# Input norms one group ahead, weights loaded a stage ahead, output stored by group, in a two-block transformer kernel

## The chip, the cores and the metric

The kernel runs on one core of one Trainium2 chip. The metric is the device time of one execution in microseconds; the time before is 2711.97 us, the median of 3 runs (2709.02 to 2723.57).

## The reference

Four layers follow each other, each as `x = x + layernorm(layer(layernorm(x)))`, on x of 4 x 1024 tokens with 256 channels in float32:

```python
x = x + _layernorm(_L0_attn_ref(_layernorm(x), Wq, Wk, Wv, Wo, bo))      # linear attention, 16 heads, elu+1
x = x + _layernorm(_L0_ffn_ref(_layernorm(x), w_gate, w_up, w_down))      # silu(gate)*up, int32 weights / 127, 256->768->256
x = x + _layernorm(_L1_attn_ref(_layernorm(x), Wqkv, bqkv, Wd, bd))       # rotary, causal softmax, triangular solve
x = x + _layernorm(_L1_ffn_ref(_layernorm(x), router, w1, w2, s_up, s_down, s_gate))  # 8 experts, top 2, one shared
```

The third layer rotates a quarter of each 16-wide head of q and k, forms the causal softmax P, and solves (I - strict lower part of P) A = diag(P) v for each head, before its output projection.

## The kernel before

All of x stays in SBUF as `x_sb`: 32 tiles of 128 tokens, worked on in 8 groups of 4 tiles (`GROUPS`, `GT`). Each stage is a function with one instruction stream per engine, written out by hand; engines meet only at semaphores. Between stages all engines join (the end of an `nc.Block`, L1917's and others' "PEq" waits in the trace), so a stage starts when the slowest engine of the last one is done. In the order of time:

1. `linear_attention_layer` (L89). SP loads x, constants and weights at the start and then has nothing to do. It runs from 0 to about 338 us.
2. `gated_ffn_layer` (L543), to about 624 us. SP loads the three int32 weights in this stage (L570, L571); DVE waits for all three (L613), casts them in place (L615, L616), and PE starts its projections after the casts (L671).
3. `rotary_projection` (L701), to about 862 us. Per tile, PE projects q, k and v (L896, `project`), DVE adds biases (L799 to L803, `biases`), POOL rotates (L763 to L773, `rotate`), PE turns q and k (L906, `turn_qk`), and ACT and DVE split the turned values into three bf16 parts (`high` L855, `parts_of` L808 and L813, `mid` L859, `low` L818). SP stores the parts of a group to DRAM (L739). Per group, the input norm is made: `inputs` (`norm_measure`, L518 to L525, on DVE), `norm_power` (L531, on POOL), `norm` (`norm_apply`, L538, on DVE); PE turns the normed tiles (L887, `turn`) and ACT copies them to `xT` (L850, `turned`), which the projections of the next group read. ACT's copy stands in its stream behind `mid` of the third tile. In group 5 ACT also issues 24 loads of keys (L697) from the stored parts of groups 0 to 3.
4. `softmax_and_solve` (L1029), to about 2072 us. The change does not touch it.
5. `output_projection` (L1498), to about 2134 us. SP reloads x from DRAM (L1525).
6. `moe_layer` (L1603), to about 2705 us. SP issues 19 weight loads at its start (L1642); PE waits for the first five before the router (L1863) and for the rest before the third expert (L1848). POOL adds a group's normed output to x (L1660) and counts `x_added`, which starts at 1.
7. `store_layer` (L1868): SP stores x to `out_x` in four transfers of 1 MB (L1876) and waits for them.

In the rotary stage DVE's order in a group is: `biases(0)`, `biases(1)`, `parts_of(0)`, `inputs(next group)`, `biases(2)`, `parts_of(1)`, `low(0)`, `norm(next group)`, `biases(3)`, and the rest. POOL's is `rotate` of tiles 0, 1, 2, then `norm_power`, then `rotate(3)`. PE's is `project(0)`, `project(1)`, `turn_qk(0)`, `project(2)`, `turn_qk(1)`, `turn(next group)`, `project(3)`, `turn_qk(2)`, `turn_qk(3)`; it then waits for `xT`.

Of the kernel before, what the change touches and what calls it, by code (L numbers as in the profile page):

```python
# [10 lines left out]
I32 = mybir.dt.int32  # L11
# [77 lines left out]
def linear_attention_layer(nc, x_sb, const, wq, wk, wv, wo, bo, x_dram):  # L89
# [4 lines left out]
    with nc.cleanup_on_exit(), ExitStack() as ctx:  # L94
# [48 lines left out]
        with nc.Block() as blk:  # L143
            @blk.sync
            def _(sp):
# [13 lines left out]
                for b in range(1, BATCH):  # L159
                    load_x(b * TPB, (b + 1) * TPB, x_loaded[b + 1])  # L160

# [381 lines left out]
def gated_ffn_layer(nc, x_sb, const, w_gate, w_up, w_down):  # L543


    with nc.cleanup_on_exit(), ExitStack() as ctx:
        sb, ps, sem = scope(nc, ctx, "ffn")
        wi_gu = sb("wi_gu", [P, 2, KC, HID], I32)
        wi_d = sb("wi_d", [P, MC, C], I32)
# [12 lines left out]
        m = {n: sem(n) for n in ("w_loaded", "w_cast", "normed", "x_turned", "xT_ready", "gate_done",  # L562
# [3 lines left out]
        with nc.Block() as blk:  # L566
            @blk.sync
            def _(sp):
                for n, w in enumerate((w_gate, w_up)):
                    sp.dma_start(wi_gu[:, n], w.rearrange("(k p) n -> p k n", p=P)).then_inc(m["w_loaded"], 16)  # L570
                sp.dma_start(wi_d[:], w_down.rearrange("(k p) n -> p k n", p=P)).then_inc(m["w_loaded"], 16)  # L571

# [15 lines left out]
            def _(dve):  # L588
# [24 lines left out]
                dve.wait_ge(m["w_loaded"], 48)  # L613
# [87 lines left out]
def rotary_projection(nc, x_sb, x_rest, const, w_qkv, b_qkv, parts, v_sb, qk_own, k_all, k_loaded, ones_in):  # L701
# [3 lines left out]
    with nc.cleanup_on_exit(), ExitStack() as ctx:  # L705
# [24 lines left out]
        with nc.Block() as blk:  # L730
# [17 lines left out]
            def _(pool):  # L748
# [36 lines left out]
            def _(dve):  # L785
# [50 lines left out]

                dve.wait_ge(m["w_loaded"], 32)
# [3 lines left out]
                inputs(0)  # L841
                norm(0)
# [39 lines left out]
            def _(pe):  # L882
# [35 lines left out]

                pe.wait_ge(m["w_loaded"], 32)
                turn(0)  # L920
# [577 lines left out]
def output_projection(nc, x_sb, x_rest, const, w_out, b_out, a_sb):  # L1498

    with nc.cleanup_on_exit(), ExitStack() as ctx:  # L1500
# [15 lines left out]
        with nc.Block() as blk:  # L1516
            @blk.sync
            def _(sp):
                sp.dma_start(w[:], w_out.rearrange("(k p) n -> p k n", p=P)).then_inc(m["w_loaded"], 16)
                sp.dma_start(bias[:], b_out).then_inc(m["w_loaded"], 16)  # L1520
                for g in range(GROUPS):
# [3 lines left out]
                    sp.dma_start(x_sb[:, tiles, :], x_rest[:, tiles, :]).then_inc(x_loaded[g % 2], 16)  # L1525

# [411 lines left out]
```

## Time and profile before

| | before |
|---|---|
| timed runs, us | 2711.97 (2709.02 to 2723.57) |
| profiled execution: time / span, us | 2721.11 / 2719.3 |
| busy: PE, DVE, ACT, POOL | 2134.6 (78%), 1413.2 (52%), 1017.1 (37%), 861.3 (32%) |
| TensorE clock granted, mean | 0.799 of full speed |
| stages 1 to 6 and the store, us | 338.3, 285.7, 238.0, 1210.0, 62.0, 571.0, 14.3 |
| PE busy in them, us | 280.9, 260.5, 129.4, 871.2, 40.9, 551.8, 0 |
| TensorE clock in them | 0.98, 0.96, 0.78, 0.63, 0.80, 0.98, 0.50 |
| last transfers: out_x, 4 x 1 MB | 4.6 / 8.4 / 11.2 us from issue to landing (min / median / max) |

Times in a row of the timeline are the start and the length in us; what stands in brackets is how long the engine sat idle before it and what ended that. "xN" is a count of merged instructions. PE and PEld are TensorE's multiplications and weight loads; DVE is VectorE, ACT ScalarE, POOL GpSimd, SP SyncE; a name with q is the queue or sequencer of the engine. PEclk is the granted TensorE clock, where 1.00 is 2.4 GHz and 0.50 is 1.2 GHz.

### The profile page before, as it was taken

The page shows a single profiled execution, that of the slowest core. Times are in us where ns is not written, and L with a number is a line of the kernel's source. Part 1 is how long each engine was busy: PE and PEld are TensorE (multiplying, and loading weights), DVE is VectorE, ACT ScalarE, POOL GpSimd, SP SyncE. Part 2 cuts the span into 40 slices and gives each one's busy share as a digit, 9 for nine tenths or more (in the row PEclk, how much of TensorE's full clock was granted, in tenths as well). Part 3 has the DMA queues.
Part 4 walks back from the last instruction along what each step waited for, and adds up shares of the span by engine and source line. Part 5 has one row for each costly group of instructions (what it writes and reads, how often), then busy time and mean ns, then how long its engine had stood idle before and what let it go on. Part 6 is the DMA issues. An engine that isn't in the chain of part 4 may idle for free. (4 is left out here: it accounts for less than half of the span.)

```text
span 2719.3 us, 51138 instructions
## 1 busy us (share of the span) xinstructions
PE 2134.6 (78%) x20792; PEld 1389.7 (51%) x20792; DVE 1413.2 (52%) x2978; ACT 1017.1 (37%) x1954; POOL 861.3 (32%) x1440
## 2 busy tenths in 40 slices
PE   6998789995644367887875467788887699999996
PEld 4666545553423245554544344554466466666664
DVE  5777633324545376667642476666744433333332
ACT  2222111111212446667754456667762122222220
POOL 2444401113322455434431556434432200000000
PEclk9999989997877555666776556666777799999998
DMA  2000010002276200010136110000002200000001
GB/s 85 2 1 1 1 35 0 0 0 105 68 111 104 20 14 14 14 14 2 14 50 69 14 14 14 14 14 2 2 3 69 74 0 1 0 0 0 0 0 62
DMA packets 92505, 68.59 MB, mean 25 GB/s; under 512 B 56483, under 2 KB 83619, under 8 KB 92163
## 3 DMA queue, kind: packets, MB, share of 16 engines
q1 hardware_dynamic: 88736, 59.08, 11.0%
q10 hardware_dynamic: 3555, 6.49, 1.7%
q8 instruction: 155, 2.54, 0.4%
q14 instruction: 59, 0.48, 0.1%
HBM read 43.99 MB, written 20.97 MB: 24 GB/s over the span
## 5 line engine op out<-in xcount | busy, mean ns | idle before, releaser
L1318 ACT ACTIVATE att_ps_s<-att_ps_s,att_neg_max 128x256 f32<-128x256 f32 (+7 forms) x512 | 365.8, 720 | 251.1 <-DVE att_neg_max L1189 250.6
L1387 PE MATMUL att_ps_s<-k_all,att_q_blk 96*128 96x512 bf16 (+3 forms) x768 | 302.3, 493 | 109.2 <-ACT att_ps_s L1318 86.2
L1189 DVE TENSOR_REDUCE att_neg_max<-att_ps_s 128x1 f32<-128x640 f32 (+7 forms) x352 | 346.1, 1026 | 60.0 <-PE att_ps_s L1390 57.5
L1175 POOL TENSOR_TENSOR att_outer<-att_leaf,att_inverse 128x31 f32<-128x31 f32 (+15 forms) x496 | 252.5, 509 | 280.0 <-DVE att_leaf L1226 242.3
L1179 POOL TENSOR_TENSOR att_inverse<-att_inverse,att_outer 128x31 f32<-128x31 f32 (+15 forms) x496 | 268.2, 541 | 38.9
L1841 PE MATMUL moe_ps_y<-moe_w,moe_hT 128*128 128x256 f32 x1152 | 262.1, 381 | 3.1 <-DVE moe_hT L1728 3.1
L1739 DVE SCALAR_TENSOR_TENSOR moe_acc<-moe_ps_y,moe_comb,moe_acc 128x256 f32<-128x256 f32 x256 | 106.2, 477 | 288.4 <-PE moe_ps_y L1841 288.4
L1841 PEld LDWEIGHTS moe_ps_y<-moe_w,moe_hT 128*128 128x128 f32 x1152 | 219.3, 191 | 64.7 <-issue 32.5
L1825 PE MATMUL moe_ps_h<-moe_xT,moe_w 128*128 128x512 f32 x512 | 233.0, 598 | 0.0
L1343 ACT ACTIVATE att_probs<-att_ps_s 128x1024 f32<-128x1024 f32 x168 | 170.9, 1026 | 147.0 <-PE att_ps_p L1428 86.8
L1415 PE MATMUL att_ps_s<-att_q_blk,k_all 99*128 99x128 bf16 x1792 | 176.5, 263 | 36.8 <-issue 11.9
L1783 ACT ACTIVATE moe_hT<-moe_ps_h 128x512 f32<-128x512 f32 x128 | 69.5, 594 | 354.1 <-PE moe_ps_h L1825 288.6
L1387 PEld LDWEIGHTS att_ps_s<-k_all,att_q_blk 96*128 96x128 bf16 x768 | 74.8, 123 | 214.1 <-ACT att_ps_s L1318 155.0
L1428 PE MATMUL att_ps_p<-att_probs,a_sb 128*16 128x128 f32 x2688 | 136.9, 335 | 58.6 <-DVE att_u_T L1240 40.3
L1415 PEld LDWEIGHTS att_ps_s<-att_q_blk,k_all 99*128 99x128 bf16 x1792 | 138.1, 119 | 79.5 <-issue 41.5
L1390 PE MATMUL att_ps_s<-att_bias_b,att_eye_b 128*128 128x128 bf16 x512 | 150.0, 304 | 0.0
L1825 PEld LDWEIGHTS moe_ps_h<-moe_xT,moe_w 128*128 128x128 f32 x512 | 97.1, 192 | 96.2 <-issue 93.7
L531 POOL TENSOR_TENSOR moe_ln_out_rstd<-moe_ln_out_var,const 128x4 f32<-128x4 f32 x8 | 8.1, 1009 | 424.1 <-DVE moe_ln_out_var L525 424.1
L1279 DVE COPY a_sb<-att_ps_g 32x128 f32<-32x128 f32 x256 | 73.4, 287 | 131.1 <-PE att_ps_g L1462 128.4
L1226 DVE STREAM_TRANSPOSE att_leaf<-x_sb 32x1024 f32<-32x1024 f32 x64 | 122.7, 1917 | 0.7
L1167 POOL MEMSET att_inverse<- 128x1024 f32 x16 | 15.3, 958 | 338.4 <-DVE att_inverse_T L1232 328.6
L1428 PEld LDWEIGHTS att_ps_p<-att_probs,a_sb 128*16 128x16 f32 x2688 | 70.0, 110 | 91.5 <-issue 62.5
(216 smaller groups left out, 3604.1 us busy)
## 6 DMA issues: line engine op xcount, KB each, us to landing
qk_parts<-rot_stage SPq DMA_DIRECT2D x8, 1536.0 KB, 5.9
att_q_blk<-qk_parts SPq DMA_DIRECT2D x192, 64.0 KB, 4.0
k_all<-qk_parts ACTq DMA_DIRECT2D x24, 256.0 KB, 22.6
k_all<-qk_parts SPq DMA_DIRECT2D x24, 256.0 KB, 11.4
x_rest<-x_sb SPq DMA_DIRECT2D x1, 4096.0 KB, 18.5
x_sb<-x_rest SPq DMA_DIRECT2D x8, 512.0 KB, 4.5
moe_w<-in_L_ffn_w SPq DMA_DIRECT2D x16, 256.0 KB, 5.0
out_x<-x_sb SPq DMA_DIRECT2D x4, 1024.0 KB, 8.4
```

The lines of the kernel that those rows point to most:

```text
L1175: pool.tensor_tensor(t, leaf[:, k + 1:LEAF, k].unsqueeze(2).broadcast_to([P, below, w]), inverse[:, k, 0:w].unsqueeze(1).broadcast_to([P, ...
L1179: pool.tensor_tensor(inverse[:, k + 1:LEAF, 0:w], inverse[:, k + 1:LEAF, 0:w], t, ALU.add).then_inc(m["leaf_step"], 1)
L1189: dve.tensor_reduce(neg_max[:, t.p % 2, t.a:t.a + n], room(t).rearrange("p (n w) -> p n w", n=n)[:, :, 0:W], AX, ALU.max, negate=True).the ...
L1226: last = dve.transpose(leaf[r].rearrange("p i j -> p (i j)"), own_T[p % 2][r, :, r].rearrange("p h i -> p i h"))
L1318: last = act.activation(out, out, ACT.Exp, bias=neg_max[:, t.p % 2, h:h + 1], accum_out=total[:, t.p % 2, h:h + 1])
L1343: act.activation(probs[:, PAST[t] % 2], room(t), ACT.Exp).then_inc(m["expd"], 1)
L1387: mm = pe.matmul(out[:, c:c + w], q_blk[0:KROWS, p % 3, h, :], k_all[0:KROWS, h, c:c + w], start=True, stop=not own)
L1390: mm = pe.matmul(out[:, W - P:W], eye_b[:], bias_b[:], start=False, stop=True)
L1415: mm = pe.matmul(room(t)[:, at:at + P], k_all[:, h0 + x, (j0 + y) * P:(j0 + y + 1) * P], q_blk[:, t.p % 3, h0 + x, :], start=True, stop=True)
L1428: mm = pe.matmul(slot_of(t.p, h0 + x), a_of(t.p, j0 + y, h0 + x), probs[:, PAST[past] % 2, at:at + P], start=(j0 + y == 0 and (h0 + x) % 8 ...
L1825: mm = pe.matmul(ps_h[:, e % 2, k2, :], w, xT[:, b, k, :], start=(k == 0), stop=(k == KC - 1))
L1841: mm = pe.matmul(ps_y[:, i, :], hT[:, e % 2, k, i * P:(i + 1) * P], w_2[:, e, k, :], start=(k == 0), stop=(k == KC - 1))
```

## The change

In the rotary stage DVE measures the next group's input (`inputs(g + 1)`) ahead of the first tile's biases and applies the norm behind the second tile's; POOL takes its power ahead of the first rotation; at the stage's start the first norm and the first turn go ahead of the waits for the weights. SP loads the weights of stage 2 at the end of its stream in stage 1, and those of stage 6 at the end of its stream in stage 5, into tensors that live across the stages. In stage 6 SP stores each group when it is added; `store_layer` is gone.

```diff
@@ rotary_projection, POOL
                     for i in range(GT):
                         n = g * GT + i
+                        if i == 0 and not last:
+                            norm_power(ln_in, pool, g + 1)
                         rotate(n, b, i)
-                        if i == 2 and not last:
-                            norm_power(ln_in, pool, g + 1)
@@ rotary_projection, DVE
                         n = g * GT + i
+                        if i == 0 and not last:
+                            inputs(g + 1)
                         biases(n, b, pair, i)
+                        if i == 1 and not last:
+                            norm(g + 1)
                         if i:
                             parts_of(n - 1, b, pair, i - 1)
                         if i > 1:
                             low(n - 2, b, i - 2)
-                        if i == 1 and not last:
-                            inputs(g + 1)
-                        if i == 2 and not last:
-                            norm(g + 1)
...
+                inputs(0)
+                norm(0)
                 dve.wait_ge(m["w_loaded"], 32)
                 dve.tensor_scalar(bias[:, 0:C], bias[:, 0:C], HD ** -0.5, None, ALU.mult
                                   ).then_inc(m["bias_scaled"], 1)
                 dve.wait_ge(m["bias_scaled"], 1)
-                inputs(0)
-                norm(0)
@@ rotary_projection, PE
+                turn(0)
                 pe.wait_ge(m["w_loaded"], 32)
-                turn(0)
@@ linear_attention_layer, SP (and the same at the end of SP in output_projection)
                 for b in range(1, BATCH):
                     load_x(b * TPB, (b + 1) * TPB, x_loaded[b + 1])
+                load_next(sp)
@@ gated_ffn_layer: the SP block with its three loads is gone
-                dve.wait_ge(m["w_loaded"], 48)
+                dve.wait_ge(w_loaded, 48)
@@ moe_layer, SP: the 19 loads are gone
+                for g in range(GROUPS):
+                    tiles, b = slice(g * GT, (g + 1) * GT), g * GT // TPB
+                    sp.wait_ge(m["x_added"], g + 2)
+                    sp.dma_start(out[b].rearrange("(t p) c -> p t c", p=P)[:, g * GT % TPB:g * GT % TPB + GT],
+                                 x_sb[:, tiles, :]).then_inc(m["stored"], 16)
+                sp.wait_ge(m["stored"], 16 * GROUPS)
@@ moe_layer, PE
-                        if first and e == 2:
-                            pe.wait_ge(m["w_rest_loaded"], 16 * (2 * NE - 2))
...
-                pe.wait_ge(m["w_loaded"], 16 * 5)
+                pe.wait_ge(w_loaded, 16 * (2 * NE + 3))
@@ new functions, called through load_next
+def load_ffn(eng, io, wi_gu, wi_d, loaded):
+    for n, name in enumerate(("L0_ffn_w_gate", "L0_ffn_w_up")):
+        eng.dma_start(wi_gu[:, n], io[name].rearrange("(k p) n -> p k n", p=P)).then_inc(loaded, 16)
+    eng.dma_start(wi_d[:], io["L0_ffn_w_down"].rearrange("(k p) n -> p k n", p=P)).then_inc(loaded, 16)
+def load_moe(eng, io, weights, loaded):      # the same 19 transfers as before, on one semaphore
...
```

## Rows read from the trace of the kernel before

**Rows 1.** Waits between 636 and 868 us: total us, times, longest

```profile
PE rot_ps_T L887 <- DVE rot_x_norm L538: 85.0, 8, 26.9
...
PE rot_ps_r L906 <- POOL rot_qk L769: 15.8, 8, 2.0
```

**Rows 2.** PE timeline, a steady group of the rotary stage (group 2)

```profile
691.80 1.98 PE L896 MATMUL rot_ps_qk<-rot_w,rot_xT 128*128 128x512 f32 x4 [0.65 <-ACT rot_xT L850]
...
707.05 1.97 PE L887 MATMUL rot_ps_T<-const,rot_x_norm 128*128 128x128 f32 x8 [6.31 <-DVE rot_x_norm L538]
708.81 2.59 PE L896 MATMUL rot_ps_qk<-rot_w,rot_xT 128*128 128x512 f32 x4
...
715.99 1.98 PE L896 MATMUL rot_ps_qk<-rot_w,rot_xT 128*128 128x512 f32 x4 [0.66 <-ACT rot_xT L850]
```

**Rows 3.** PE timeline, eight transposes of the second stage behind busy projections

```profile
366.65 1.04 PE L646 MATMUL ffn_ps_T<-const,ffn_x_norm 128*128 128x128 f32 x8
```

**Rows 4.** DVE timeline, the same steady group of the rotary stage

```profile
693.73 0.69 DVE L818 TENSOR_TENSOR rot_stage<-rot_rest,rot_stage 128x512 bf16<-128x512 f32 x1 [0.69 <-ACT rot_stage L859]
694.68 0.42 DVE L799 SCALAR_TENSOR_TENSOR rot_qk<-rot_ps_qk,rot_bias 128x256 f32<-128x256 f32 x1 [0.26 <-PE rot_ps_v L896]
...
699.19 1.40 DVE L518 BATCH_NORM_STATS2 rot_ln_in_stats<-x_sb 128x6 f32<-128x256 f32 x4
...
701.03 0.17 DVE L525 TENSOR_SCALAR rot_ln_in_var<-rot_ln_in_mv 128x4 f32<-128x4 f32 x1
...
712.30 0.42 DVE L799 SCALAR_TENSOR_TENSOR rot_qk<-rot_ps_qk,rot_bias 128x256 f32<-128x256 f32 x1 [5.31 <-PE rot_ps_v L896]
```

**Rows 5.** POOL timeline, the same group

```profile
695.52 0.46 POOL L763 TENSOR_TENSOR rot_rot<-rot_qk,const 128x128 f32<-128x128 f32 x1 [3.95 <-DVE rot_qk L801]
...
704.56 1.01 POOL L531 TENSOR_TENSOR rot_ln_in_rstd<-rot_ln_in_var,const 128x4 f32<-128x4 f32 x1
```

**Rows 6.** Timeline, the start of the rotary stage and its first group

```profile
624.29 0.37 SPq L733 DMA_DIRECT2D rot_w<-in_L_attn_Wqkv  x1
...
631.08 0.29 DVE L838 TENSOR_SCALAR rot_bias<-rot_bias 128x256 f32<-128x256 f32 x1 [10.04 <-DMA rot_bias<-in_L_attn_bqkv]
631.41 1.41 DVE L518 BATCH_NORM_STATS2 rot_ln_in_stats<-x_sb 128x6 f32<-128x256 f32 x4
...
639.20 3.78 PE L896 MATMUL rot_ps_qk<-rot_w,rot_xT 128*128 128x512 f32 x4 [1.16 <-ACT rot_xT L850]
...
659.26 3.46 PE L896 MATMUL rot_ps_qk<-rot_w,rot_xT 128*128 128x512 f32 x4
```

**Rows 7.** Groups 4, 5: us; PE, PEld, DVE, ACT, POOL busy; PEclk; DMA share; GB/s

```profile
740.03:766.54 26.51, 17.57 (x56) 10.68 (x56) 14.77 (x38) 5.69 (x11) 10.19 (x21) 0.81 0.18 59
766.54:811.42 44.88, 15.38 (x56) 9.59 (x56) 14.87 (x38) 5.59 (x11) 10.19 (x21) 0.70 1.02 154
```

**Rows 8.** ACT timeline, group 5: first cast behind the key loads

```profile
793.27 0.59 ACT L855 CAST rot_stage<-rot_ps_r 128x512 bf16<-128x512 f32 x1 [24.83 <-issue]
```

**Rows 9.** Timeline, the start of the second stage

```profile
345.66 1.07 ACT L624 COPY ffn_xT<-ffn_ps_T 128x512 f32<-128x512 f32 x2 [14.97 <-PE ffn_ps_T L646]
...
347.70 1.83 DVE L615 CAST ffn_wi_gu<-ffn_wi_gu 128x1536 f32<-128x1536 int32 x2 [4.11 <-DMA ffn_wi_d<-in_L_ffn_w_down]
...
350.46 3.78 PE L658 MATMUL ffn_ps_gate<-ffn_xT,ffn_wi_gu 128*128 128x512 f32 x4 [4.83 <-DVE ffn_wi_d L616]
```

**Rows 10.** Timeline, the start of the sixth stage: first matmul on its weights

```profile
2142.64 3.55 PE L1812 MATMUL moe_ps_T<-moe_w_r,moe_xT 128*128 128x9 f32 x16 [1.25 <-ACT moe_xT L1768]
```

**Rows 11.** Timeline, the end of the kernel

```profile
2702.00 2.34 POOL L1660 TENSOR_TENSOR x_sb<-x_sb,moe_z 128x1024 f32<-128x1024 f32 x1 [1.57 <-DVE moe_z L538]
...
2705.24 5.66 SPq L1876 DMA_DIRECT2D out_x<-x_sb  x4
```

**Rows 12.** DMA issues: KB each, median us from issue to landing

```profile
x_sb<-x_rest SPq DMA_DIRECT2D x8, 512.0 KB, 4.5
```

**Rows 13.** DVE timeline, four norm applications of the first stage beside POOL's adds

```profile
334.57 2.19 DVE L312 TENSOR_SCALAR lin_z<-lin_y,lin_mv_out,lin_rs_out 128x256 f32<-128x256 f32 x4 [1.15 <-POOL lin_rs_out L177]
```

More of the change, by code:

```diff
@@ L561, in gated_ffn_layer @@
         ln_out = group_norm(sb, sem, "ln_out", EPS / (SCALE * SCALE), const)
-        m = {n: sem(n) for n in ("w_loaded", "w_cast", "normed", "x_turned", "xT_ready", "gate_done",
+        m = {n: sem(n) for n in ("w_cast", "normed", "x_turned", "xT_ready", "gate_done",
                                    "up_done", "gate_grown", "h_ready", "y_done", "y_normed", "x_added")}
@@ L566, in gated_ffn_layer @@
         with nc.Block() as blk:
[L567 to L571, printed above, removed]
             @blk.gpsimd
@@ L1631, in moe_layer @@
         ln_out = group_norm(sb, sem, "ln_out", EPS, const)
-        m = {n: sem(n) for n in ("w_loaded", "w_rest_loaded", "normed", "x_turned", "xT_ready", "routed", "logits_out",
+        m = {n: sem(n) for n in ("stored", "normed", "x_turned", "xT_ready", "routed", "logits_out",
                                    "topped", "r_grown", "router_step", "comb_ready", "h_done", "h_ready",
@@ L1640, in _ @@
             def _(sp):
-                def load(dst, src, loaded="w_rest_loaded"):
-                    sp.dma_start(dst, src).then_inc(m[loaded], 16)
-                load(w_r[:], router.rearrange("(k p) n -> p k n", p=P), "w_loaded")
-                for e in range(NE):
-                    loaded = "w_loaded" if e < 2 else "w_rest_loaded"
-                    load(w_1[:, e], w1[e].rearrange("(k p) n -> p k n", p=P), loaded)
-                    load(w_2[:, e], w2[e].rearrange("(k p) n -> p k n", p=P), loaded)
-                load(w_s[:], s_up.rearrange("(k p) n -> p k n", p=P))
-                load(w_2[:, NE], s_down.rearrange("(k p) n -> p k n", p=P))
+                for g in range(GROUPS):
[4 more added lines that the diff above has]
+                sp.wait_ge(m["stored"], 16 * GROUPS)
             @blk.gpsimd
@@ L1862, in _ @@
                 turn(0)
-                pe.wait_ge(m["w_loaded"], 16 * 5)
+                pe.wait_ge(w_loaded, 16 * (2 * NE + 3))
                 route(0, 0)
                 run_steps(pe, GROUPS, step)
-def store_layer(nc, x_sb, out):
-    with ExitStack() as ctx:
-        stored = ctx.enter_context(nc.semaphore("stored"))
-        with nc.Block() as blk:
-            @blk.sync
-            def _(sp):
-                for b in range(BATCH):
-                    sp.dma_start(out[b].rearrange("(t p) c -> p t c", p=P),
-                                 x_sb[:, b * TPB:(b + 1) * TPB, :]).then_inc(stored, 16)
-                sp.wait_ge(stored, 16 * BATCH)
+def load_ffn(eng, io, wi_gu, wi_d, loaded):
[3 more added lines that the diff above has]
+def load_moe(eng, io, weights, loaded):
+    w_r, w_1, w_2, w_s = weights
+    eng.dma_start(w_r[:], io["router"].rearrange("(k p) n -> p k n", p=P)).then_inc(loaded, 16)
+    for e in range(NE):
+        eng.dma_start(w_1[:, e], io["L1_ffn_w1"][e].rearrange("(k p) n -> p k n", p=P)).then_inc(loaded, 16)
+        eng.dma_start(w_2[:, e], io["L1_ffn_w2"][e].rearrange("(k p) n -> p k n", p=P)).then_inc(loaded, 16)
+    eng.dma_start(w_s[:], io["L1_ffn_shared_gate_up"].rearrange("(k p) n -> p k n", p=P)).then_inc(loaded, 16)
+    eng.dma_start(w_2[:, NE], io["L1_ffn_shared_down"].rearrange("(k p) n -> p k n", p=P)).then_inc(loaded, 16)
 def build(nc, io, out, spans, n_const):
@@ L1901, in build @@
                 softmax_and_solve(nc, x_sb, const, parts, a_sb, qk_own, k_all, k_loaded, ones_in)
-            output_projection(nc, x_sb, x_rest, const, io["L1_attn_Wd"], io["L1_attn_bd"], a_sb)
-        moe_layer(nc, x_sb, const, io["router"], io["L1_ffn_w1"], io["L1_ffn_w2"],
-                  io["L1_ffn_shared_gate_up"], io["L1_ffn_shared_down"])
-        store_layer(nc, x_sb, out)
+            weights = [mid.enter_context(nc.sbuf_tensor(f"moe_w{n}", shape, F32)) for n, shape in enumerate(
+                ([P, KC, NC_R], [P, NE, KC, C], [P, NE + 1, KC, C], [P, KC, 2 * C]))]
+            output_projection(nc, x_sb, x_rest, const, io["L1_attn_Wd"], io["L1_attn_bd"], a_sb,
+                              lambda eng: load_moe(eng, io, weights, moe_loaded))
+            moe_layer(nc, x_sb, const, weights, moe_loaded, out)
 _TURNED = ["L0_attn_Wq", "L0_attn_Wk", "L0_attn_Wv", "L0_attn_Wo", "L0_ffn_w_gate", "L0_ffn_w_up", "L0_ffn_w_down",
```

27 lines of the change are left out of this document (14 added, 13 removed).

## The prediction

> **What bounds the kernel now.** I read the profile in four steps. The table by stage first: no engine is full over the whole span, so each stage has its own limit. Stage 4, untouched, takes 1210 us. Stages 2 and 6 are PE's (260.5 of 285.7 us, 551.8 of 571.0), so nothing inside them can gain and only their edges can. The rotary stage is nobody's: 238.0 us with PE busy 129.4, DVE 118.8, POOL 82.6 and the clock at 0.78. Second, the waits of that stage: PE waited 85.0 us in 8 waits for DVE's normed input [rows 1]. The timeline splits this: 20.2 at the stage's start, 26.9 in group 5, and 6.3 in each of the six others. Third, one steady group, 24.2 us from first projection to first projection [rows 2]: PE stands 6.31 us before it may turn the next group, then does the eight transposes in 1.97 us at half clock, where eight transposes behind busy projections take 1.04 [rows 3], and then a projection in 2.59 us instead of 1.98 to 1.88. The cause is order: DVE measures the input only at 699.19 and POOL takes its power at 704.56, behind the rotation of the third tile [rows 4, 5]. Fourth, the edges: both early stages stand for a DMA before their first DVE or PE work [rows 6, 9], and 14.3 us of stores hang at the end with no engine at work [rows 11].
>
> **The steady group of the rotary stage.** Taken away: the wait of 6.31; 0.93 on the transposes (1.97 to 1.04); about 0.7 on the following projection (2.59 to 1.88). What is late next: DVE ends the last `low` of the old group at 694.42 (693.73 + 0.69) and starts the biases of the first tile at 694.68 [rows 4]. Now the measure stands between. It takes 2.01 from the start of its statistics to the end of the variance (699.19 to 701.20), so the biases start some 1.7 later, at 696.4. POOL takes the power (1.01) as soon as the variance is there, at 696.5, and begins the rotation at 697.55, against 695.52 before [rows 5]. PE's turn of the first tile is thus 2.0 us late, and all of PE's queue stands behind it (`project(2)`, `turn_qk(1)`, the turn of the next group, `project(3)`). The norm itself is ready at about 699.9 and PE asks for it at 702.6, so that wait is gone. The other end of the group keeps its length: from the biases of the last tile (712.30) to the next group's first projection (715.99) it is 3.69 us [rows 4, 2], because ACT copies `xT` only behind `mid` of the third tile, which waits for DVE behind `project(3)`. Sum for group 2: 6.31 + 0.93 + 0.71 - 2.0 = 5.95, a period of 18.2. That is above DVE's work in a group (14.8, as in [rows 7]) and PE's, so neither becomes the bound.
>
> **The other groups.** The cold projection is 2.88 in group 1 and 2.44 in group 3, so these save 6.2 and 5.8. In group 0 the new measure runs before PE's first projection is even done, so the 2.0 are not paid; its projection took 3.46 [rows 6]: 6.37 + 0.93 + 1.58 = 8.9. Group 4 (26.5 us [rows 7]) began cold by 1.7 us; that hides most of the delay: 6.3 + 0.9 + 1.3 - 0.3 = 8.2. Group 5 (44.9 us [rows 7]) is held by ACT, which issues 24 key loads and takes up its casts only at 793.27 [rows 8]. This stays. But while ACT issues, DVE can now make the norm and PE the turn and the last projection. After ACT is back: 1.2 us to the biases of the third tile, 2.8 to those of the fourth (one reduce, two subtractions and three biases lie between them), 3.69 to the next group, 7.7 in all where 18.15 passed (793.27 to 811.42): 10.4 saved. Group 6 then starts with PE cold from that block; in group 0, also cold, the turn of the first tile came 8.3 us after the group's start and not 7.3, so I take 5.9 - 1.0 = 4.9. Group 7 has no next norm: 0. Together 8.9 + 6.2 + 5.95 + 5.8 + 8.2 + 10.4 + 4.9 = 50.4 us.
> Bounds of the 2.0: it cannot be under 0, as nothing ahead of PE's turn becomes earlier; and if POOL and DVE disturb each other it grows. Four norm applications beside POOL's adds took 2.19 us [rows 13], against 1.38 alone in this stage. The new norm stands beside POOL's rotation. DVE has 0.4 us and POOL 0.8 us to spare there before PE needs the second rotation, so at most 0.8 per group, 4.8 over six, could be lost; I take 0, for the slack covers most of it.
> The Trainium skill (SBUF — State Buffer, "Who interferes with whom") goes further: DVE's two-input operations in SBUF and GpSimd take an exclusive lock, and the loser stands still. By that rule the sum would be those 4.8 us smaller, and [rows 13] agree with it in kind.
>
> **Start of the rotary stage.** DVE stood for the DMA of the bias until 631.08 and began the statistics at 631.41; the first projection came 7.79 later, at 639.20 [rows 6]. Now it measures as soon as the stage opens (SP's first issue was at 624.29 [rows 6], and DVE starts within 0.1 of SP in the second stage), at about 624.35, which gives 632.1 for the projection. The weights and the bias are there at 631.0, so they are not late. Saved: 7.1. The cover is thin, 1.1 us; with a DMA slower by two it is 6.
>
> **Start of stage 2.** DVE waited 4.11 for the weights, then cast for 2.7 us; PE began at 350.46 [rows 9]. With the weights long there the casts follow the norm at 343.6 and end at 346.4; ACT's copy ends at 346.73 and decides, so PE begins at 346.8. Saved: 3.6. SP has issued its last x load by 10.8 us, when the three extra transfers (2.3 MB) enter behind them; SP has nothing else to do for 327 us, and x is ahead of them in the queue. Cost 0, at worst the 2 us of a late x tile.
>
> **Start of stage 6.** The first matmul on weights waited for ACT's `xT` and not for a DMA [rows 10], and PE ran on through the third expert. Moving 19 loads gives 0 there. In stage 5 they are issued behind the last reload of x, near 2090, some 10 us of SP's time, and have 44 us until the stage ends; DVE, with a steady 5.9 us per group, sets that stage. Cost 0. The removed PE wait ended with no idle time: 0.
>
> **The end.** POOL's last add ends at 2704.34 and the span at 2719.3; the four stores are issued from 2705.24 on [rows 11]. Now seven groups are stored under PE's work, one per 68 us, and one of 512 KB is left. A transfer of that size takes 4.5 from issue to landing in the other direction [rows 12]; the lowest of the four 1 MB stores was 4.6. So it lands at 2704.4 + 4.5 = 2708.9, plus 0.9 for the join that stood before the store and 0.4 after it: 2710.2. Saved 9.1. Bounds: 2.7 (256 KB) and 8.4 (median of the 1 MB stores) give 10.9 and 5.2.
> By the Trainium skill (DMA: Bandwidth & Descriptors, "Anatomy of one DMA — SWDGE (gpsimd) path") a transfer, though one of GpSimd's queue, costs 2.0 us and its bytes at 436 GB/s, an estimate of 3.2 us here and 1.3 us more saved; the reload's 4.5 speaks against it.
>
> **Sum.** 3.6 + 7.1 + 50.4 + 0 + 9.1 = 70.2 us. From the profiled execution's 2721.1 this leaves 2650.9. That execution is 9.1 above the median of the timed runs, within their spread (to 2723.6); against the median the sum gives 2711.97 - 70.2 = 2641.8. I predict 2642.
>
> **Rivals.**
> *The wait comes back as a cold clock* (0.15). PE keeps two gaps in a group, 2.0 before the first turn and about 3 before the next group. Before, a gap of this size twice preceded a cold start (groups 4 and 7) and five times did not. If it does every time, the first projection takes 5.3 instead of 2.7 us, of which the new delay of DVE hides some: up to 2.4 more per group, over six groups 14: 2656.
> *The queues of group 5* (0.08). The key loads fill the DMA engines (share 1.02 in group 5 [rows 7]), by the windows until about 822, and the parts of group 5 must be stored behind them before ACT may start on group 7. That store was issued at 814; it is now issued 10 us after ACT's return instead of 21, and is needed 33 after it. By the full engines it lands at 31. If it lands 5 to 10 late, or the key loads themselves take longer, group 5's gain is gone: 2652.
> *The clock stays up* (0.06). With 4 us less idle time in a group the cold starts of groups 6 and 7 go too, and half of the 2.0 hides: +1.0, +1.7, +5: 2634.
> *Slower than before* (0.01). The measure ahead of the first biases makes every group run at half clock throughout: four projections of 5.3, four turns of 1.0, one of 2.0 and gaps of 5 are 32 us, above 24.2. Over seven groups that costs 55 against 20 gained at the edges: 2747. It decides from a period of 27 us. Against it: even in the slow group 4, with longer gaps, 0.81 of full clock was granted [rows 7].
> The forecast itself, a gain of 62 to 78, has 0.70.
>
> **Numbers.** Range: 2624 to 2668. It holds the forecast, the cold clock and the queues with the spread of the runs (a few us each way); the low end is the clock that stays up with the shortest store. A change of 0.5% (13.6 us) is about what can be told from none. All cases but the last, and those where nearly all of group time comes back (0.02), are faster: 0.97, same 0.02, slower 0.01.
>
> **What would show it.** In the profile after: PE's wait for `rot_x_norm` down from 85.0 to some 14 us, all at the stage's start; a steady period of 18.2 with a wait of about 2 for POOL's rotation ahead of `turn_qk(0)`; the transposes x8 in 1.04; the rotary stage at about 180 us (238.0 - 57.5); ACT's block of 25 us still there; PE's first projection in stage 2 some 3.6 earlier; no SP loads in stage 6; a last store of 512 KB. The prediction is wrong if the period stays above 20, if `xT` comes later than 3.7 behind the biases of the last tile, or if the first norm still waits for a DMA.

## The result and the profile after

The changed kernel takes 2645.12 us (median of 4 runs, 2639.01 to 2648.81) against 2713.8 of the kernel before (4 runs), a ratio of 0.9734 with a 95% interval of 0.9717 to 0.9752. The forecast was 2642 with a range of 2624 to 2668. In what follows, a projection is called warm when the granted clock was 1.00 in it and cold when it was at the lower level for most of it: 0.56 in the one at 683.15 below, against 1.00 in the one at 665.04.

PE's waits between 560 and 820 us in the changed kernel (total us, times, longest):

```profile
PE rot_ps_r L899 <- POOL rot_qk L762: 36.1, 13, 16.0
PE rot_ps_T L880 <- DVE rot_x_norm L539: 13.1, 1, 13.1
PE rot_ps_qk L889 <- ACT rot_xT L843: 5.2, 8, 1.3
```

The wait for the norm, 85.0 us in 8 times [rows 1], is one wait of 13.1, at the start of the stage. POOL's rotation is now what PE waits for; 16.0 of its 36.1 is the block of ACT's key loads, which before reached PE as a late norm and now reaches it as a late rotation.

PE's timeline over a steady group (group 2) of the changed kernel:

```profile
665.04 1.98 PE L889 MATMUL rot_ps_qk<-rot_w,rot_xT 128*128 128x512 f32 x4 [0.65 <-ACT rot_xT L843]
...
672.30 0.66 PE L899 MATMUL rot_ps_r<-const,rot_qk 128*128 128x128 f32 x4 [1.83 <-POOL rot_qk L762]
...
675.81 1.04 PE L880 MATMUL rot_ps_T<-const,rot_x_norm 128*128 128x128 f32 x8
...
681.85 0.66 PE L899 MATMUL rot_ps_r<-const,rot_qk 128*128 128x128 f32 x4 [1.98 <-POOL rot_qk L762]
683.15 3.44 PE L889 MATMUL rot_ps_qk<-rot_w,rot_xT 128*128 128x512 f32 x4 [0.65 <-ACT rot_xT L843]
```

Against [rows 2]: the period is 683.15 - 665.04 = 18.11 us and was 24.19; the eight transposes take 1.04 and follow without idle time where 6.31 stood; a new wait of 1.83 for POOL stands ahead of the first tile's turn; and the next group starts cold, with a projection of 3.44 instead of 1.98. DVE in the same group, then the same place of the next one:

```profile
667.58 1.40 DVE L519 BATCH_NORM_STATS2 rot_ln_in_stats<-x_sb 128x6 f32<-128x256 f32 x4
669.53 0.42 DVE L792 SCALAR_TENSOR_TENSOR rot_qk<-rot_ps_qk,rot_bias 128x256 f32<-128x256 f32 x1
...
671.53 2.14 DVE L539 TENSOR_SCALAR rot_x_norm<-x_sb,rot_ln_in_mv,rot_ln_in_rstd 128x256 f32<-128x256 f32 x4
...
687.74 0.42 DVE L792 SCALAR_TENSOR_TENSOR rot_qk<-rot_ps_qk,rot_bias 128x256 f32<-128x256 f32 x1
```

The measure stands ahead of the first biases, as in the diff. These begin 4.49 us behind the group's first projection when it is warm (669.53 - 665.04) and 4.59 when it is cold (687.74 - 683.15): the measure and not PE decides when they start. The margin is small: PE's first tile is projected 2.85 us behind the group's start when warm and 4.54 when cold (687.69), so this cold start used the margin of 1.6 us up. That is the reading on which the cold clock turns, below.

ACT's block, the start of the second stage, the head of the rotary stage and the end of the kernel:

```profile
720.49 25.45 ACTq L690 DMA_DIRECT2D k_all<-qk_parts  x24
745.98 0.59 ACT L848 CAST rot_stage<-rot_ps_r 128x512 bf16<-128x512 f32 x1 [24.88 <-issue]
...
346.77 1.07 ACT L617 COPY ffn_xT<-ffn_ps_T 128x512 f32<-128x512 f32 x2 [14.96 <-PE ffn_ps_T L639]
347.99 3.75 PE L651 MATMUL ffn_ps_gate<-ffn_xT,wi_gu 128*128 128x512 f32 x4 [1.25 <-ACT ffn_xT L617]
...
621.66 0.37 SPq L726 DMA_DIRECT2D rot_w<-in_L_attn_Wqkv  x1
...
629.52 3.35 PE L889 MATMUL rot_ps_qk<-rot_w,rot_xT 128*128 128x512 f32 x4 [1.25 <-ACT rot_xT L843]
...
2630.96 2.34 POOL L1647 TENSOR_TENSOR x_sb<-x_sb,moe_z 128x1024 f32<-128x1024 f32 x1 [1.57 <-DVE moe_z L539]
2633.33 0.37 SPq L1635 DMA_DIRECT2D out_x<-x_sb  x1
```

The block is as long as before, 24.88 against 24.83 [rows 8]. In the second stage PE waits for ACT and no longer for a cast behind a DMA [rows 9]. The rotary stage's first projection starts 7.86 us after SP's first issue, before 14.91 [rows 6]. At the end one store of 512 KB hangs behind the last add; four of 1 MB did [rows 11].

The stages of the changed kernel as windows, in order (us, PE, PEld, DVE, ACT and POOL busy, granted clock, DMA share, GB/s):

```profile
0.00:340.17 340.17, 280.18 (x2488) 195.82 (x2488) 242.13 (x528) 89.48 (x225) 143.16 (x183) 0.98 0.08 25
340.17:621.66 281.49, 260.37 (x832) 153.36 (x832) 91.54 (x259) 37.79 (x65) 35.05 (x24) 0.97 0.00 0
621.66:798.80 177.14, 120.92 (x448) 73.24 (x448) 120.47 (x297) 45.24 (x80) 83.61 (x169) 0.85 0.58 139
798.80:2002.03 1203.23, 859.67 (x14848) 555.15 (x14848) 710.24 (x1150) 719.65 (x1377) 538.33 (x1024) 0.65 0.15 18
2002.03:2063.81 61.78, 40.82 (x192) 34.76 (x192) 36.49 (x112) 16.25 (x24) 26.99 (x16) 0.80 0.48 156
2063.81:2633.30 569.49, 551.74 (x1984) 364.94 (x1984) 213.61 (x632) 107.85 (x183) 35.04 (x24) 0.98 0.02 7
2633.30:2637.20 3.90, 0.00 (x0) 0.00 (x0) 0.00 (x0) 0.00 (x0) 0.00 (x1) 0.50 0.40 134
```

With boundaries drawn alike in each trace (the first statistics of a stage on DVE, SP's first load of the rotary stage, ACT's table load of the fourth, SP's first load of the fifth, the end of POOL's last add), the lengths in us are:

| kernel | 1 | 2 | rotary | 4 | 5 | 6 | end | span |
|---|---|---|---|---|---|---|---|---|
| before | 339.1 | 285.2 | 237.8 | 1210.9 | 61.9 | 569.5 | 15.0 | 2719.3 |
| changed | 340.2 | 281.5 | 177.1 | 1203.2 | 61.8 | 569.5 | 3.9 | 2637.2 |
| e1 | 335.9 | 285.4 | 184.5 | 1209.6 | 61.9 | 569.6 | 14.9 | 2661.9 |
| e2 | 339.1 | 281.7 | 228.7 | 1206.4 | 61.9 | 569.6 | 3.9 | 2691.2 |
| e3 | 337.7 | 281.8 | 170.8 | 1216.7 | 61.8 | 569.5 | 3.9 | 2642.1 |
| e4 | 338.5 | 281.5 | 176.9 | 1213.6 | 61.8 | 569.6 | 4.0 | 2645.7 |
| e5 | 340.0 | 281.7 | 160.8 | 1209.4 | 61.9 | 569.6 | 3.9 | 2627.2 |
| e6 | 339.2 | 281.4 | 181.2 | 1212.6 | 61.9 | 569.5 | 3.9 | 2649.7 |
| e7 | 337.9 | 280.8 | 156.0 | 1209.8 | 61.9 | 569.6 | 4.0 | 2619.9 |
| e8 | 336.1 | 281.8 | 177.7 | 1209.8 | 61.8 | 569.5 | 14.7 | 2651.4 |
| e9 | 335.9 | 282.0 | 163.7 | 1206.8 | 61.9 | 569.6 | 3.9 | 2623.7 |
| e10 | 337.0 | 281.7 | 150.6 | 1213.3 | 61.6 | 571.0 | 3.9 | 2619.1 |
| e11 | 338.6 | 281.5 | 181.0 | 1206.1 | 61.9 | 569.6 | 3.9 | 2642.4 |
| e12 | 339.0 | 281.7 | 148.2 | 1212.2 | 61.7 | 569.4 | 3.9 | 2616.1 |

Between the first two rows lie 82.1 us, but 68.7 between the medians. 7.7 of the 82.1 is stage 4, which no edit touches, and which takes 1203 to 1217 us over these fourteen traces; 1.1 the other way is stage 1. DVE, ACT and POOL are equally busy in it each time; PE is busy 859.7 us at a granted clock of 0.65 in the shortest and 877.2 at 0.63 in the longest. So a term of a few us is read from its own stage, and the medians say only the sum.

### The profile page after: what moved, and what is told of

It reads as the page before. It is cut to its first block and busy times, and to the rows that moved or that the text cites. A ratio compares the mean times of both kernels' runs of the same rounds, so it can differ in the third digit from the quotient of the medians.

```text
span 2637.2 us, 51130 instructions
## 1 busy us (share of the span) xinstructions
PE 2113.7 (80%) x20792; PEld 1377.3 (52%) x20792; DVE 1414.5 (54%) x2978; ACT 1016.3 (39%) x1954; POOL 862.2 (33%) x1440
## 5 line engine op out<-in xcount | busy, mean ns | idle before, releaser
L1812 PE MATMUL moe_ps_h<-moe_xT,moe_w 128*128 128x512 f32 x576 | 261.7, 598 | 0.0
L1812 PEld LDWEIGHTS moe_ps_h<-moe_xT,moe_w 128*128 128x128 f32 x576 | 109.2, 192 | 108.1 <-issue 105.2
L1421 PEld LDWEIGHTS att_ps_p<-att_probs,a_sb 128*16 128x16 f32 x2688 | 68.7, 108 | 90.1 <-issue 61.2
```

The lines of the kernel that those rows point to most:

```text
L1421: mm = pe.matmul(slot_of(t.p, h0 + x), a_of(t.p, j0 + y, h0 + x), probs[:, PAST[past] % 2, at:at + P], start=(j0 + y == 0 and (h0 + x) % 8 ...
L1812: mm = pe.matmul(ps_h[:, e % 2, k2, :], w, xT[:, b, k, :], start=(k == 0), stop=(k == KC - 1))
```

## The experiments

Each ran beside the kernel before on the same chip (e1 to e4 in one series, e5 to e8 in a second, e9 to e12 in a third). Before took 2720.81, 2715.89 and 2718.11 us there.

**e1, the order alone.** The kernel before, with the changed order in DVE's and POOL's loops of the rotary stage; loads and stores as before.

```diff
+                        if i == 0 and not last:
+                            norm_power(ln_in, pool, g + 1)
                         rotate(n, b, i)
-                        if i == 2 and not last:
-                            norm_power(ln_in, pool, g + 1)
...
+                        if i == 0 and not last:
+                            inputs(g + 1)
                         biases(n, b, pair, i)
+                        if i == 1 and not last:
+                            norm(g + 1)
...
-                        if i == 1 and not last:
-                            inputs(g + 1)
-                        if i == 2 and not last:
-                            norm(g + 1)
```

> The kernel before with one edit alone: in the rotary stage's loop the measure, the power and the norm of the next group stand where the change puts them; the first norm, the loads and the stores stay as before. My theory (the norm's place in the queues of DVE and POOL made PE's wait of 6.3 us a group): the eight groups, from the first projection of group 0 to that of group 7, take 142 to 145 us as in the changed kernel (142.8) and not 196.3 as before; the total is 50 to 54 us below before, ratio 0.980 to 0.982. Rival (the norm is ready earlier only because the stage's head and the loads moved too): the groups stay above 180 us and the total gains under 20 us.

2665.33 us, ratio 0.9807 [0.9779, 0.9835]; the rotary stage 184.5. The groups, from first projection to first projection, took 143.6 us.

**e2, the edges alone.** The changed kernel with the order of before (the diff of e1, backwards).

> The changed kernel with the rotary loop's order of before: only the edges are changed (first norm ahead of the weights, loads a stage ahead, stores by group). My theory: the edges give 3.7 (start of stage 2) + 7.1 (head of the rotary stage) + 11 (stores) = 22 us, so the ratio to before is 0.990 to 0.994, and the groups take 194 to 198 us. Rival (the edges only hide each other, or the extra transfers in stage 1 cost it 1 us or more): under 15 us, ratio above 0.9945.

2698.44 us, ratio 0.9934 [0.9912, 0.9956]; the groups took 196.0 us. e4 is the changed kernel again in the same series.

> The changed kernel unaltered, on the chip of the other three. Both theories: ratio 0.972 to 0.975. It shows how far the untouched fourth stage, 1210.9 us in the profiled execution before and 1203.2 in the one after, differs from run to run: if that 7.7 us belongs to the change it is 1203 again, and 1211 in the kernel with the loop's order alone; if it is spread, it lies anywhere between 1200 and 1213 in all four.

2645.52 us, 0.9725 [0.9695, 0.9754]. PE's waits in the rotary stage of e1, then of e2:

```profile
PE rot_ps_T L887 <- DVE rot_x_norm L538: 20.0, 1, 20.0
```

```profile
PE rot_ps_T L880 <- DVE rot_x_norm L539: 77.7, 8, 26.8
```

e1 keeps the one long wait at the head and loses the other seven; e2 does the reverse (85.0 - 77.7 = 7.3, the head). The order gives 55.5 us, the edges 22.4, together 77.9, where both at once give 75.3: they add up, within the spread of the runs. e1's sixth stage, with its loads still inside, takes 569.6, as in every other kernel, so moving those 19 loads is worth nothing.

e1 also has a cold start that is not free. Its second group came in cold through its first projection and into the second one, and took 19.02 us (653.71 to 672.73), where the groups behind it took 18.02 or 18.03:

```profile
653.71 3.78 PE L896 MATMUL rot_ps_qk<-rot_w,rot_xT 128*128 128x512 f32 x4 [0.63 <-ACT rot_xT L850]
...
658.99 2.25 PE L896 MATMUL rot_ps_qk<-rot_w,rot_xT 128*128 128x512 f32 x4
...
672.73 3.19 PE L896 MATMUL rot_ps_qk<-rot_w,rot_xT 128*128 128x512 f32 x4 [0.66 <-ACT rot_xT L850]
```

**e3, the measure behind the first biases.** The changed kernel; DVE measures behind `biases` of the first tile, POOL takes the power behind its `rotate`.

```diff
+                        rotate(n, b, i)
                         if i == 0 and not last:
                             norm_power(ln_in, pool, g + 1)
-                        rotate(n, b, i)
...
+                        biases(n, b, pair, i)
                         if i == 0 and not last:
                             inputs(g + 1)
-                        biases(n, b, pair, i)
```

> The changed kernel with the measure one step later: DVE takes it behind the biases of the first tile, POOL takes the power behind the rotation of the first tile; the norm stays behind the biases of the second tile. My theory (the changed order costs 2.0 us at the turn of the first tile, because the biases stand behind the measure and the rotation behind the power): PE's wait ahead of the first turn goes, the steady period falls from 18.05 to 16.5 to 17.2, and the rotary stage from 177.1 to 169 to 173 us; ratio 0.970 to 0.973. Rival (the period is set by the chain at the group's end, or the norm is now too late for PE's turn): the period stays within 0.4 of 18.05 or the wait for the norm comes back, and the stage stays at 176 us or more.

2643.6 us, 0.9726 [0.9699, 0.9753]; the rotary stage 170.8. Two first projections of e3, one warm, one cold:

```profile
645.54 1.98 PE L889 MATMUL rot_ps_qk<-rot_w,rot_xT 128*128 128x512 f32 x4 [0.65 <-ACT rot_xT L843]
...
662.15 3.16 PE L889 MATMUL rot_ps_qk<-rot_w,rot_xT 128*128 128x512 f32 x4 [0.45 <-ACT rot_xT L843]
```

The group that starts warm takes 16.61 us (645.54 to 662.15), the one that starts cold 17.81 (662.15 to 679.96). The delay that the measure puts on PE is thus real (18.11 - 16.61 = 1.5), and with it goes the cover of the cold start, which now costs 1.2. The stage is 6.3 shorter than in the changed kernel: three warm groups saved 1.42 each and the last one 1.67, but two cold ones only 0.30 and 0.84, the group with ACT's block nothing, and the first took 0.72 more: the measure had not been in the way there, and now is. The total cannot be told from e4's, stage 4 having taken 1216.7 in e3's trace.

**e5, the keys from SP.** ACT's 24 key loads of group 5 move to SP's queue, six behind the store of each of groups 2 to 5.

```diff
-                    if g == GROUPS // 2 + 1:
-                        for c in range(4):
-                            load_keys(act, k_all, k_source(parts), 0, c, k_loaded[c])
...
+                    if 2 <= g <= 5:
+                        stored = g // 2
+                        sp.wait_ge(parts_stored[0], 16 * (stored + 1))
+                        sp.wait_ge(parts_stored[1], 16 * (stored + 1))
+                        load_keys(sp, k_all, k_source(parts), 0, g - 2, k_loaded[g - 2])
```

> The changed kernel with the 24 key loads of group 5 taken off ACT's queue and issued by SP, six each behind the stores of groups 2 to 5. My theory (group 5 lasts 34.5 us because ACT stands 25 us in the issue of the loads, while nobody needs the keys before stage 4): group 5 falls to 18 to 19 us, the rotary stage from 177.1 to 159 to 163 us, the total to about 2629, ratio 0.965 to 0.969. Rival (the loads fill the DMA engines wherever they are issued, and the stores of the parts behind them in SP's queue then hold ACT in the later groups): groups 5 to 7 stay 8 us or more above 18, or stage 4 starts later on its first q loads, and the stage stays above 168 us.

2629.3 us, 0.9666 [0.9634, 0.9699]; the stage 160.8, 16.3 less. SP's queue in e5:

```profile
687.27 7.37 SPq L690 DMA_DIRECT2D k_all<-qk_parts  x6
704.82 0.38 SPq L732 DMA_DIRECT2D qk_parts<-rot_stage  x1
705.30 7.51 SPq L690 DMA_DIRECT2D k_all<-qk_parts  x6
```

Group 5 takes 18.12 us instead of 34.52. What stood on ACT was the issuing, and it is harmless on a queue that nothing waits behind. An issue has no price of its own, though. The key loads held SP for 7.37 / 6 = 1.23 us each and ACT for 25.45 / 24 = 1.06 on average, but single ones on ACT took 0.37 to 3.56 us in the kernel before. Stores show the same: the four to `out_x` that follow each other in the kernel before took 0.38 to 3.14, the eight of the changed kernel, each alone in the queue, 0.37 or 0.38. In ns, min/median/max, the key loads before, then the stores before and changed:

```profile
L697 ACTq DMA_DIRECT2D k_all<-qk_parts x24: 366/668/3556, 767.8 to 792.0; - x24
```

```profile
L1876 SPq DMA_DIRECT2D out_x<-x_sb x4: 384/998/3137, 2705.2 to 2707.8; - x4
```

```profile
L1635 SPq DMA_DIRECT2D out_x<-x_sb x8: 372/372/384, 2168.5 to 2633.3; - x8
```

In the changed kernel's block the first 15 key loads were issued in 9.35 us and the last nine took 16.1, with the DMA engines full (share 1.06 or more from 724 us on). The rows fit an issue that must wait when enough is in flight ahead of it; what it waits for was not tried.

**e6, the early copy.** ACT copies the next group's `xT` ahead of `high` and `mid` of the third tile. The question is whether its late copy, which makes the 3.69 us between the last tile's biases and the next group, sets the period.

```diff
+                        if i == GT - 2 and not last:
+                            turned(g + 1, 1 - b)
                         high(n, b, i)
                         mid(n, b, i)
-                        if i == GT - 2 and not last:
-                            turned(g + 1, 1 - b)
```

> The changed kernel with ACT's copy of xT ahead of the first cast of the third tile instead of behind its second. My theory of the changed loop: PE waits at the group's end for ACT (0.65 us), but the period is made by a chain through DVE: biases of the last tile, last low, measure, biases of the first tile, rotation, PE's turn. The early copy lets PE start the next group 0.8 us sooner and it waits as much longer at the first turn, so the period stays 18.0 and the stage 176 to 178 us. Rival (ACT's copy sets the period, as my prediction had it with its 3.69 us at the group's end): 0.8 us less in each of seven groups or more, the stage at 171.5 or below.

2644.96 us, 0.9725 [0.9696, 0.9754]; the stage 181.2, 4 longer, which neither side expected. PE in e6:

```profile
666.04 0.66 PE L899 MATMUL rot_ps_r<-const,rot_qk 128*128 128x128 f32 x4 [1.98 <-POOL rot_qk L762]
666.53 1.88 PE L889 MATMUL rot_ps_qk<-rot_w,rot_xT 128*128 128x512 f32 x4
...
674.61 0.66 PE L899 MATMUL rot_ps_r<-const,rot_qk 128*128 128x128 f32 x4 [2.75 <-POOL rot_qk L762]
675.10 3.15 PE L889 MATMUL rot_ps_qk<-rot_w,rot_xT 128*128 128x512 f32 x4
...
685.85 0.66 PE L899 MATMUL rot_ps_r<-const,rot_qk 128*128 128x128 f32 x4 [1.98 <-POOL rot_qk L762]
```

The group starts without a wait, and the first tile's turn still comes 8.57 us behind the last turn of the group before (674.61 - 666.04), as in the changed kernel (672.30 - 663.73): DVE's measure and POOL's power set that stretch, so what PE gained it stands for, 2.75 instead of 1.83. And the clock now falls there, onto the third projection, which nothing covers: 685.85 - 666.04 = 19.81. The next group had no cold projection and took 18.12 (685.85 to 703.97). A cold start that costs nothing at a group's start (changed kernel) costs 1.7 us behind the first turn. That the early copy gained nothing where the clock held (18.12) answers the question: ACT's copy does not set the period.

**e7, e3, e5 and e6 together.**

> The changed kernel with all three: measure behind the first biases, keys from SP, ACT's copy first. My theory: the gains of the first two add up and the early copy now gives a little, as DVE no longer measures ahead of the first biases: a steady period of 15.8 to 16.6, the stage at 146 to 153 us, ratio 0.960 to 0.965. Rival (with shorter groups the stores of 1.5 MB and the keys of 1.5 MB a group fill the DMA engines, and ACT waits for the store of two groups before): periods of 18 or more in groups 4 to 7 and the stage above 157 us.

2621.79 us, 0.9646 [0.9614, 0.9677]; the stage 156.0, longer than the 146 to 153 expected. Its groups take 17.38 to 17.39 us from transposes to transposes, five of them with a cold first projection, and the warm one among them 16.25.

**e8, the stores in one go** at the end, 4 of 1 MB behind the last add (one run, no interval); all else as changed.

```diff
-                for g in range(GROUPS):
...
+                sp.wait_ge(m["x_added"], GROUPS + 1)
+                for b in range(BATCH):
+                    sp.dma_start(out[b].rearrange("(t p) c -> p t c", p=P),
+                                 x_sb[:, b * TPB:(b + 1) * TPB, :]).then_inc(m["stored"], 16)
```

> The changed kernel with the output stored in four transfers of 1 MB when the last group is added, within the last stage. My theory (the 15.0 us of before were the landing of 4 MB, and the 3.9 of after is one 512 KB transfer of 2.9 us and the join): 13.5 to 14.5 us from POOL's last add to the end, 0.9 below before for the join that is now behind. Rival (a good part of the 15.0 was the separate stage): under 12 us.

The end takes 14.7 us instead of 3.9, just outside the 13.5 to 14.5 expected, and all else stays: the stores alone are the end's gain, to 0.3 of what before had.

**e9, e3 and e5 without the early copy.**

> The changed kernel with the keys loaded from SP and the measure behind the first biases, without the early copy of e7. Theory: the early copy is worth nothing, the other two add up: stage three 177.1 - 16.3 (e5) - 6.3 (e3) = 154.5 us (153 to 157), about e7's 156.0; a group takes 16.6 us from a warm start and 17.8 from a cold one; median 2620 to 2627. Rival: the early copy is part of e7's gain (e7's groups from a warm start took 16.26, not 16.6): stage three 157 to 160 and a median 2 us or more over e7's.

2625.8 us, 0.9656 [0.9633, 0.968]; the stage 163.7. Both were missed: the theory by 9 us, and the rival's stage by 4, though its median came (4 us over e7's). Five of the groups started cold, and they took 18.30 or 19.25 us, not the 17.8 of e3. PE in e9:

```profile
660.68 3.78 PE L891 MATMUL rot_ps_qk<-rot_w,rot_xT 128*128 128x512 f32 x4 [0.58 <-ACT rot_xT L848]
665.96 2.23 PE L891 MATMUL rot_ps_qk<-rot_w,rot_xT 128*128 128x512 f32 x4
679.93 3.45 PE L891 MATMUL rot_ps_qk<-rot_w,rot_xT 128*128 128x512 f32 x4 [0.65 <-ACT rot_xT L848]
```

The first group there is cold into its second projection (19.25 in all), the other comes back within the first (18.30). The price of a cold start without cover ran from 1.1 (e7: 17.38 against 16.25) over 1.2 (e3) and 1.7 (e6) to 2.6 here.

**e10, e9 with a filler.** While PE waits for POOL's rotation ahead of a group's last turn, it runs six matmuls into PSUM that nobody reads.

```diff
+                def fill(out, b, i):
+                    for _ in range(6):
+                        pe.matmul(out, xT[:, b, 0, i * P:(i + 1) * P], w[:, 0, 0:C],
+                                  start=True, stop=True)
...
+                    pe.wait_ge(m["v_biased"], g * GT + GT - 1)
+                    fill(ps_v[:, 0, C:2 * C], b, GT - 1)
                     turn_qk(g * GT + GT - 1, GT - 1)
```

> e9, and PE runs six idle projections of 128x256 (into PSUM that nobody reads) while it waits for POOL ahead of the last transposes of each group, a wait of 1.98 us. Theory: it is this idle time that costs the clock at a group's start, and the cold start costs 1.2 us a group where the measure no longer covers it (17.81 against 16.61 in e3): now nearly all groups start warm, 16.6 us each, stage three 149 to 153 us and 3 to 6 us under e9's; the first projection of a group 1.88 to 2.0 us. Rival: the clock falls whatever PE does there, or the filler holds up the transposes: the stage as in e9 or longer, first projections over 2.9 us in half of the groups.

2618.48 us, 0.9631 [0.9609, 0.9652]; the stage 150.6, as expected, but 13.1 less than e9's and not 3 to 6, since e9's cold starts had cost more than thought. PE in e10, then the window 640 to 730 of e9 and of e10:

```profile
674.47 2.76 PE L897 MATMUL rot_ps_v<-rot_w,rot_xT 128*128 128x256 f32 x12
677.06 0.60 PE L906 MATMUL rot_ps_r<-const,rot_qk 128*128 128x128 f32 x4
677.92 1.98 PE L891 MATMUL rot_ps_qk<-rot_w,rot_xT 128*128 128x512 f32 x4 [0.26 <-ACT rot_xT L848]
```

```profile
640.00:730.00 90.00, 76.14 (x276) 45.24 (x275) 73.79 (x184) 27.21 (x49) 50.08 (x102) 0.89 0.59 129
```

```profile
640.00:730.00 90.00, 87.06 (x371) 58.23 (x370) 81.46 (x196) 31.72 (x57) 55.38 (x112) 1.00 0.67 138
```

The wait of 1.98 is filled, the clock is 1.00 of full speed instead of 0.89, every group starts warm and takes 16.62 us. The filler holds up the last turn by 0.45 (3.03 behind the turn before it, against 2.58), which ACT's copy hides. So it was the idle time that cost the clock.

**e11, e6 with the filler** in both of PE's waits of a group; **e12, e7 with the filler** as in e10.

> e6 (the changed kernel with ACT's copy of the next group ahead), and the same idle projections in PE's two waits of a group: ahead of its first and of its last transposes of q and k (2.75 and 1.98 us in e6). Theory: e6 lost to the clock alone: its groups with a cold third projection took 19.81, the one without 18.12, so with the clock kept up all take 18.1, stage three 172 to 177 us instead of 181.2. Rival: the early copy costs something else: stage three stays at 179 to 183.

> e7 (keys from SP, measure behind the first biases, early copy) with the idle projections ahead of the last transposes of each group. Theory: a group from a cold start took 17.38 in e7 and the one from a warm start 16.26; with all warm the stage takes 156.0 - 6 x 1.13 = 149 us (147 to 151), 1 to 3 us under e10's since the early copy is worth 0.35 a group from a warm start; median 2613 to 2620. Rival (the clock falls anyway, or it is bound elsewhere): stage three 155 to 157 as in e7.

e11: 2648.07 us, 0.9746 [0.9717, 0.9776]; the stage 181.0 and not 172 to 177. The groups did what the theory said, 18.13 us each, all warm; from the second group's transposes to the seventh's it took 90.65 us against e6's 97.36. But PE had no idle time left in these groups, and elsewhere the filler, two times about 2.6 us a group, is longer than the wait that it stands in. Around the key block (35.6 us from transposes to transposes, e6 32.4), in the last group (23.7 from its transposes to its last turn, e6 20.9) and in the first (15.9 to the second transposes, e6 15.0) it cost 3.2, 2.8 and 0.9: the 6.7 is given back. The number fell to the rival, its cause did not.
e12: 2618.54 us, 0.9637 [0.9613, 0.966] (one of its four executions took 8225 us, as none else did, for a reason that nothing here shows; the interval leaves it out); the stage 148.2, groups of 16.26 us. The 2.4 us of stage that the early copy gives once the clock holds don't show beside e10's median.

## Why the prediction was right

By its own terms, in us:

| term | predicted | in the traces |
|---|---|---|
| start of stage 2 | 3.6 | 3.7 |
| head of the rotary stage | 7.1 | 7.05 |
| groups 0 to 6 | 50.4 | 53.6 |
| start of stage 6 | 0 | 0.0 |
| end | 9.1 | 11.1 |
| sum | 70.2 | 75.5 |

**The groups.** The forecast per group was 8.9, 6.2, 5.95, 5.8, 8.2, 10.4, 4.9; from first projection to first projection they saved 10.6, 6.5, 6.1, 6.0, 8.5, 10.4, 5.6. The wait of 6.31, the transposes and the delay by the measure (2.0 forecast; 1.83 as a wait, 1.5 of period by e3) are in the rows above. The miss is mostly group 0, 1.7 more: its first projection took 3.35 and not 3.78 [rows 6], and PE was warm right behind it, where before the next two were slow too (1.91 and 2.33). The 3.69 us at a group's end came as forecast (679.47 to 683.15), but not for the reason given: by e6 ACT's copy does not set the period, DVE's chain from the last biases through the measure to the next ones does.
**Group 5.** The reading that ACT's block stays but that the next group's norm, turn and last projection move under it gave 10.4, and 10.36 came. The rival of the full queues did not happen: the block is 0.05 longer, and group 7 takes 26.5 us as before. The prediction did not ask what makes ACT's block; e5 answers that.
**DVE beside POOL.** The norm's four applications do stretch, 2.14 against 1.38 alone, and POOL's last product ahead of PE's turn with them in the two warm groups, 0.55 against 0.45 in a cold one, where the norm comes later:

```profile
671.70 0.55 POOL L762 TENSOR_TENSOR rot_qk<-rot_rot 128x128 f32<-128x128 f32 x1
...
707.84 0.45 POOL L762 TENSOR_TENSOR rot_qk<-rot_rot 128x128 f32<-128x128 f32 x1
```

The period lost only that 0.1 (18.11 against 18.03): the slack named in the prediction took the rest. The Trainium skill (SBUF — State Buffer, "Who interferes with whom") has an exclusive lock, and this trace agrees that the two engines disturb each other, but not that the loser stands still: in the 2.14 us POOL was busy almost throughout. The prediction named two-input operations, while the norm is a TENSOR_SCALAR, with one tensor as input. The 4.8 us that the sum would have lost did not appear.
**The end.** The mis-sized term. A last store of 512 KB was priced at the 4.5 us of a reload of that size [rows 12]; the stores land in 2.9:

```profile
x_sb<-x_rest SPq DMA_DIRECT2D x8, 512.0 KB, 4.4
out_x<-x_sb SPq DMA_DIRECT2D x8, 512.0 KB, 2.9
```

A price was borrowed across the direction; that is 1.6 of the 2.0, and the rest is the join ahead of the store (0.9), which went, against 1.0 behind its landing instead of 0.4. The 3.2 estimated from the Trainium skill (DMA: Bandwidth & Descriptors, "Anatomy of one DMA — SWDGE (gpsimd) path") was the nearer one.
**The cold clock.** This rival had 0.15 and a price of up to 2.4 us a group. Its condition came true in most groups (first projections of 3.15, 3.44, 3.38 at 647.01, 683.15 and 701.18, and two behind the block). Its price did not, in this trace: those three groups took 18.03 us each, the warm one 18.11. The prediction had half of the reason, that DVE's new delay hides some. It hides all as long as the first tile is projected within about 4.5 us, when the measure ends. Where the clock came back later, DVE waited for PE again, in the changed kernel behind ACT's block (a group of 18.55):

```profile
759.03 0.42 DVE L792 SCALAR_TENSOR_TENSOR rot_qk<-rot_ps_qk,rot_bias 128x256 f32<-128x256 f32 x1 [0.80 <-PE rot_ps_v L889]
```

One group that began like that took 19.02 in e1, 18.97 in e5 and 19.02 in e8, all with the order of the changed kernel. That no steady group of the changed kernel's trace did is in part luck, worth about 1 us. e3, e6, e7 and e9 show the price where the cover is gone: 1.1 to 2.6 us. It is also one reason why removing the delay alone (e3) paid 6.3 and not six times 1.5.
**The total.** The terms make 75.5, the medians' difference is 68.7 in the first comparison and 75.3 in e4's; stage 4's spread of 14 us is larger than any error of the sum. That 68.7 fell within 1.5 us of the 70.2 forecast is luck; the stages' terms, off by 5.3, are the test of the working.

## What to carry to other kernels

Where one engine makes the next group's input, place that work by what its consumer's queue reaches first, and price the delay that it puts on the work behind it; both are read from one steady group. A cold start has no fixed price: it costs only what no other chain covers (nothing, or 1 us when it lasts longer, in the changed loop), so an edit that shortens the covering chain (e3), or that moves PE's idle time to an uncovered place (e6), pays for it. Fill such a wait with spare matmuls (e10: 13 us of a 164 us stage), and only where there is a wait to fill (e11); the best kernels here, e10 and e12, take 2618.5 us, 27 less than the changed one.

## What was not expected of the hardware

- Issuing a key load of 256 KB held its engine 1.06 us on average on ACT (0.37 to 3.56 singly) and 1.23 to 1.30 on SP, against 0.38 for a store of 1.5 MB with nothing ahead of it; the fourth of four stores of 1 MB in a row took 3.14. It is the later issues of a series that are slow. Whether the number of loads or their bytes do that was not tried.
- Stores of 512 KB from SBUF landed in 2.9 us, all eight, where the reloads of 512 KB took 4.4 (median).
- The clock came back at different times: a cold first projection took 2.84 (before) to 3.78, and where it took 3.75 or 3.78 the second one was slow too (2.02 to 2.35), except behind ACT's block (1.88). What decides between them stays open.
